# Cross-attention and experts: VectorE's exp as a row of five operations a step, and the next first tile's scores behind the second tile's sums

## The diff under test

ScalarE takes the lone block of every sixth step (33 of 200) instead of every tenth (20). Six of VectorE's seven operations for a lone block stand in one row for all steps, and each step runs the next five of that row behind its own read of the bank (L794 or the copy); before, a step ran all six for its blocks, or the last three where it copied. The exps have four buffers for each tile instead of three, and the integer part two instead of one. On TensorE the second tile's sums come one step later (three steps behind instead of two) and stand ahead of the next first-tile scores, which now come last, next to the following lone scores. The switch of pairs moves from the second step of a pair to the third, where two first-tile sums in a row wait for the copy of bank 7, ahead of the next first-tile scores.

```diff
-    return g % 10 == 6
+    return g % 6 == 5
...
-        probs = sb("probs", [P, 6 * UNITS * BANK])
-        probs_a = [probs[:, k * UNITS * BANK:(k + 1) * UNITS * BANK] for k in range(3)]
-        probs_b = [probs[:, k * UNITS * BANK:(k + 1) * UNITS * BANK] for k in range(3, 6)]
+        probs = sb("probs", [P, 8 * UNITS * BANK])
+        probs_a = [probs[:, k * UNITS * BANK:(k + 1) * UNITS * BANK] for k in range(4)]
+        probs_b = [probs[:, k * UNITS * BANK:(k + 1) * UNITS * BANK] for k in range(4, 8)]
...
-        whole = free[:, 0:BANK].bitcast(I32)
+        whole = [free[:, (7 * k) * BANK:(7 * k + 1) * BANK].bitcast(I32) for k in range(2)]
...
+            def in_row(n):
+
+                k, at = divmod(n, 6)
+                new, old = k < len(lone), k > 0
+                if at == 0 and old:
+                    term(k - 1, 2, 0)
+                elif at == 1 and new:
+                    fraction(k)
+                elif at == 2 and old:
+                    term(k - 1, 1, 1 if new else 0)
+                elif at == 3 and new:
+                    exponent(k)
+                elif at == 4 and old:
+                    finish(k - 1, 1 if new else 0)
+                elif at == 5 and new:
+                    term(k, 3, 0, first=True)
...
-            old = None
             for g in range(ALL_STEPS):
                 u, s = divmod(g, STEPS)
-                k = len(made)
                 if act_takes(g):
                     dve.wait_ge(lone_scored, g + 1)
-                    nc.vector.tensor_copy(probs_b[g % 3][:, 3 * BANK:4 * BANK], banks[:, 4, :]).then_inc(lone_taken, 1)
-                    if old is not None:
-                        for d in (2, 1):
-                            term(k - 1, d, 0)
-                        finish(old, k - 1, 0)
-                    new = None
+                    nc.vector.tensor_copy(probs_b[g % 4][:, 3 * BANK:4 * BANK], banks[:, 4, :]).then_inc(lone_taken, 1)
                 else:
                     whole_part(g)
-                    if old is not None:
-                        term(k - 1, 2, 0)
-                    fraction(g, k)
-                    if old is not None:
-                        term(k - 1, 1, 1)
-                    exponent(k)
-                    if old is not None:
-                        finish(old, k - 1, 1)
-                    term(k, 3, 0, first=True)
-                    made.append(g)
-                    new = g
-                old = new
-                if s == 1 and u:
-                    take_sums(u - 1)
+                for n in range(5 * g, 5 * g + 5):
+                    in_row(n)
+                    if n == 5 * g + 2 and s == 2 and u:
+                        take_sums(u - 1)
...
-            for g in range(ALL_STEPS + 2):
+            for g in range(ALL_STEPS + 3):
                 u, s = divmod(g, STEPS)
                 if g < ALL_STEPS:
                     if g:
                         pe.wait_ge(b_done, g)
                     score_lone(g)
 
-                swap = s == 1 and 0 < u < PAIRS
-                if swap:
-                    sums_b(g - 2)
+                new_pair = s if 0 < u < PAIRS else None
+                if new_pair == 2:
+                    sums_b(g - 3)
                     sums_rest(u - 1)
-                elif 1 <= g <= ALL_STEPS:
+                elif new_pair != 1 and 1 <= g <= ALL_STEPS:
                     if g == ALL_STEPS:
                         pe.wait_ge(a_done, g)
                     sums_a(g - 1)
                 if g < ALL_STEPS:
                     pe.wait_ge(lone_taken, g + 1)
                     score_b(g)
+                if new_pair == 2:
+                    pe.wait_ge(o_copied, u)
+                    sums_a(g - 2)
+                    sums_a(g - 1)
+                elif g >= 3:
+                    if g > ALL_STEPS:
+                        pe.wait_ge(b_done, g - 2)
+                    sums_b(g - 3)
                 if g + 1 < ALL_STEPS:
                     pe.wait_ge(a_done, g + 1)
                     score_a(g + 1)
-                if swap:
-                    pe.wait_ge(o_copied, u)
-                    sums_a(g - 1)
-                elif g >= 2:
-                    if g >= ALL_STEPS:
-                        pe.wait_ge(b_done, g - 1)
-                    sums_b(g - 2)
             sums_rest(PAIRS - 1)
```

More of the change, by code:

```diff
@@ L576, in exp_lone @@
                 act.wait_ge(lone_taken, g + 1)
-                lone = probs_b[g % 3][:, 3 * BANK:4 * BANK]
+                lone = probs_b[g % 4][:, 3 * BANK:4 * BANK]
                 nc.scalar.activation(lone, lone, ACT.Exp, scale=EXP_SCALE).then_inc(lone_exp, 1)
@@ L584, in _ @@
                 act.wait_ge(a_scored, 4 * (g + 1))
-                nc.scalar.activation(probs_a[g % 3].rearrange("p (b n) -> p b n", n=BANK), banks[:, 0:4, :], ACT.Exp,
+                nc.scalar.activation(probs_a[g % 4].rearrange("p (b n) -> p b n", n=BANK), banks[:, 0:4, :], ACT.Exp,
                                      scale=EXP_SCALE).then_inc(a_done, 1)
@@ L589, in _ @@
                 act.wait_ge(b_scored, 3 * (g + 1))
-                nc.scalar.activation(probs_b[g % 3][:, 0:3 * BANK].rearrange("p (b n) -> p b n", n=BANK),
+                nc.scalar.activation(probs_b[g % 4][:, 0:3 * BANK].rearrange("p (b n) -> p b n", n=BANK),
                                      banks[:, 4:7, :], ACT.Exp, scale=EXP_SCALE).then_inc(b_done, 1)
@@ L787, in _, with fraction @@
             nc.vector.memset(wo_last, 0.0).then_inc(wo_last_zeroed, 1)
-            made = []
+            lone = [g for g in range(ALL_STEPS) if not act_takes(g)]
             def whole_part(g):
+                k = lone.index(g)
                 dve.wait_ge(lone_scored, g + 1)
-                nc.vector.tensor_scalar(whole, banks[:, 4, :], EXP_BIAS, 0.0, ALU.add, ALU.max).then_inc(lone_taken, 1)
-            def fraction(g, k):
-                dve.wait_ge(lone_taken, g + 1)
+                nc.vector.tensor_scalar(whole[k % 2], banks[:, 4, :], EXP_BIAS, 0.0, ALU.add, ALU.max)\
+                  .then_inc(lone_taken, 1)
+            def fraction(k):
+                dve.wait_ge(lone_taken, lone[k] + 1)
                 links[0] += 1
-                nc.vector.tensor_scalar(frac_i[k % 2], whole, MANT, UNIT_EXP, ALU.bitwise_and, ALU.bitwise_or)\
+                nc.vector.tensor_scalar(frac_i[k % 2], whole[k % 2], MANT, UNIT_EXP, ALU.bitwise_and, ALU.bitwise_or)\
                   .then_inc(vchain, 1)
@@ L803, in exponent @@
                 links[0] += 1
-                nc.vector.tensor_scalar(expo_i[k % 2], whole, EXPO, None, ALU.bitwise_and).then_inc(vchain, 1)
+                nc.vector.tensor_scalar(expo_i[k % 2], whole[k % 2], EXPO, None, ALU.bitwise_and).then_inc(vchain, 1)
             def term(k, d, behind, first=False):
@@ L811, in term, with finish @@
                                                ALU.add, ALU.mult).then_inc(vchain, 1)
-            def finish(g, k, behind):
+            def finish(k, behind):
                 dve.wait_ge(vchain, links[0] - behind)
-                nc.vector.scalar_tensor_tensor(probs_b[g % 3][:, 3 * BANK:4 * BANK], poly[k % 2], EXP_D[0], expo[k % 2],
-                                               ALU.add, ALU.mult).then_inc(lone_done, 1)
+                nc.vector.scalar_tensor_tensor(probs_b[lone[k] % 4][:, 3 * BANK:4 * BANK], poly[k % 2], EXP_D[0],
+                                               expo[k % 2], ALU.add, ALU.mult).then_inc(lone_done, 1)
+            def in_row(n):
[13 more added lines that the diff above has]
+                    term(k, 3, 0, first=True)
             def take_sums(u):
@@ L873, in _ @@
                           .then_inc(attn_ready, 1)
[L874 to L877, removed]
+            for n in range(5 * ALL_STEPS, 6 * len(lone) + 6):
+                in_row(n)
             take_sums(PAIRS - 1)
@@ L1101, in sums_a @@
                     k = 2 * c + hh
-                    unit_sums(unit, u, 2 * s, probs_a[g % 3][:, k * BANK:(k + 1) * BANK], first=s == 0)
+                    unit_sums(unit, u, 2 * s, probs_a[g % 4][:, k * BANK:(k + 1) * BANK], first=s == 0)
             B_AT = {0: 1, 1: 2, 2: 0, 3: 3}
@@ L1116, in sums_b @@
                     k = B_AT[unit]
-                    unit_sums(unit, u, 2 * s + 1, probs_b[g % 3][:, k * BANK:(k + 1) * BANK])
+                    unit_sums(unit, u, 2 * s + 1, probs_b[g % 4][:, k * BANK:(k + 1) * BANK])
             def sums_rest(u):
```

## The computation

```python
logits = jnp.einsum('bhqd,bhkd->bhqk', q * SCALE, k)      # 16 heads, 1024 queries, 6404 keys
logits = jnp.where(mask[:, None, None, :], -jnp.inf, logits)
attn = jax.nn.softmax(logits, axis=-1)
out = jnp.einsum('bhqk,bhkd->bhqd', attn, v)
```

## Baseline

| | before |
|---|---|
| time, median of 3 runs | 967.32 us (965.25 to 968.64) |
| profiled execution, its span | 968.4 us, 966.6 us |
| PE busy | 799.0 us (83%) |
| DVE (VectorE) busy | 813.9 us (84%) |
| ACT (ScalarE) busy | 708.8 us (73%) |
| chain that ended last | DVE 68%, PE 16%, ACT 10% |
| granted TensorE clock, 150 to 850 us | 0.98 to 1.00 |

### One profiled run, no edit

The page is one execution under the profiler, slowest core; times in us unless marked ns, Lnnn a source line. Parts: engine busy times, 40 slices in busy tenths (PEclk is TensorE's granted clock), DMA queues, the critical chain, the costliest instruction groups (busy, mean ns, idle before and its releaser), DMA issues.

```text
span 966.6 us, 13994 instructions
## 1 busy us (share of the span) xinstructions
PE 799.0 (83%) x5549; PEld 212.8 (22%) x5549; DVE 813.9 (84%) x1668; ACT 708.8 (73%) x511; POOL 35.8 (4%) x59
## 2 busy tenths in 40 slices
PE   3770688888888888888888888888888888869998
PEld 2450111111111111111111111111111111136665
DVE  5890499989998999899989999998999899965444
ACT  1460588988997988898888988988989889912221
POOL 3460000000000000000000000000000000000000
PEclk9995799999999999999999999999999999977999
DMA  9463300010001000100000010001000001000000
GB/s 187 116 159 106 106 16 1 1 54 2 1 1 55 1 2 8 48 1 2 25 31 1 1 35 21 1 1 50 6 1 2 4 1 39 1 0 12 22 33 22
DMA packets 23277, 28.44 MB, mean 29 GB/s; under 512 B 4767, under 2 KB 18819, under 8 KB 22415
## 3 DMA queue, kind: packets, MB, share of 16 engines
q1 hardware_dynamic: 16495, 24.18, 8.6%
q10 hardware_dynamic: 6720, 3.41, 2.0%
HBM read 19.95 MB, written 6.90 MB: 28 GB/s over the span
## 4 chain that ended last, share of the span: by engine, by line
DVE 68%; PE 16%; ACT 10%; DMA 2%; SPq 2%; ACTq 1%; issue 1%; DVEq 0%
DVE ctx_in L810 30%; DVE ctx_in L794 10%; DVE probs L815 10%; DVE ctx_in L804 6%; DVE ctx_in L799 6%; ACT probs L590 5%; PE banks L1208 3%; PE banks L1200 3%; PE banks L1202 3%; ACT probs L585 3%; PE banks L1064 2%; DMA kparts_dram<-probs 2%; PE banks L1094 2%; ACTq L517 1%; DVE probs L836 1%
## 5 line engine op out<-in xcount | busy, mean ns | idle before, releaser
L1094 PE MATMUL banks<-probs,v_all 128*9 128x512 f32 x3200 | 421.1, 599 | 13.6 <-DVE ctx_in L822 10.6
L585 ACT ACTIVATE probs<-banks 128x2048 f32<-128x2048 f32 x200 | 374.7, 1874 | 0.0
L810 DVE SCALAR_TENSOR_TENSOR ctx_in<-ctx_in 128x512 f32<-128x512 f32 x540 | 367.9, 681 | 1.5
L590 ACT ACTIVATE probs<-banks 128x1536 f32<-128x1536 f32 x200 | 290.3, 1451 | 85.0 <-PE banks L1064 83.9
L1064 PE MATMUL banks<-qaug,kaug 52*128 52x512 bf16 x1600 | 250.3, 384 | 93.9 <-DVE ctx_in L794 43.9
L794 DVE TENSOR_SCALAR ctx_in<-banks 128x512 int32<-128x512 f32 x180 | 122.8, 682 | 76.7 <-PE banks L1064 76.7
L1064 PEld LDWEIGHTS banks<-qaug,kaug 52*128 52x128 bf16 x1600 | 66.9, 93 | 484.0 <-ACT probs L590 206.8
L815 DVE SCALAR_TENSOR_TENSOR probs<-ctx_in 128x512 f32<-128x512 f32 x180 | 122.8, 682 | 0.7
L1094 PEld LDWEIGHTS banks<-probs,v_all 128*9 128x9 f32 x3200 | 47.7, 88 | 146.0 <-issue 127.8
L799 DVE TENSOR_SCALAR ctx_in<-ctx_in 128x512 int32<-128x512 int32 x180 | 75.3, 418 | 0.7
L804 DVE TENSOR_SCALAR ctx_in<-ctx_in 128x512 int32<-128x512 int32 x180 | 75.1, 417 | 0.0
(11 more groups left out here) (138 smaller groups left out, 290.9 us busy)
## 6 DMA issues: line engine op xcount, KB each, us to landing
kparts_dram<-probs SPq DMA_DIRECT2D x12, 384.0 KB, 8.0
kaug<-kparts_dram SPq DMA_DIRECT2D x14, 300.2 KB
ctx_in<-ctx ACTq DMA_DIRECT2D x4, 832.0 KB, 18.2
kaug<-kparts_dram SPq DMA_DIRECT2D x14, 200.1 KB
nT<-w_up SPq DMA_DIRECT2D x8, 256.0 KB, 2.6
qaug<-qparts_dram SPq DMA_DIRECT2D x12, 128.0 KB
kaug<-kparts_dram SPq DMA_DIRECT2D x14, 100.1 KB
wdown<-w_down SPq DMA_DIRECT2D x1, 1024.0 KB, 8.5
```

What stands on the lines that cost most here:

```text
L585: nc.scalar.activation(probs_a[g % 3].rearrange("p (b n) -> p b n", n=BANK), banks[:, 0:4, :], ACT.Exp, scale=EXP_SCALE).then_inc(a_done, 1)
L590: nc.scalar.activation(probs_b[g % 3][:, 0:3 * BANK].rearrange("p (b n) -> p b n", n=BANK), banks[:, 4:7, :], ACT.Exp, scale=EXP_SCALE).th ...
L810: nc.vector.scalar_tensor_tensor(poly[k % 2], frac[k % 2] if first else poly[k % 2], EXP_D[d], frac[k % 2], ALU.add, ALU.mult).then_inc(vc ...
L1094: return nc.tensor.matmul(banks[32 * unit:32 * unit + VW, 7, :], v_all[:, tile, 2 * u + unit // QC, :], unit_probs, start=first, stop=Fals ...
```

## Expected

The loop from ScalarE's second exp through TensorE's scores and sums was to bound steps, 3.34 us with the extra exp; 967 - 56 (steps) + 11 (7 switches, 4 uneven rows and late scores) = 922 us, range 904 to 944.

## Timing with the edit

Faster: a run takes 4.0% less time than it did.

The kernel after took 927.26 us (median of 4 runs, 925.07 to 934.64) against 967.58 us for the kernel before beside it: ratio of the means 0.960, 95% interval 0.9544 to 0.9656. The forecast was 922 us, in a range of 904 to 944.

The account below looks back on a forecast made before the run.

Parts of the forecast that it names:

- The switch of pairs: Attention stage, between pairs of heads: step grows from 5.34 to an estimated 6 us, 7 us lost in all.
- VectorE's exp chain: VectorE in the attention stage: 3.68 us between exponentials started in a row bounds most steps before the change.
- The next limit: ScalarE's second exp, TensorE's lone scores, sums, remaining scores, back to ScalarE: 3.29 us a step.
- the extra exp: ScalarE taking a lone tile: adds 0.34 us once in six steps, giving 3.34 us a step.
- uneven VectorE rows and late first-tile scores: Attention steps on VectorE and TensorE: may take another 4 us of the saving.
- the rival of the prediction: First-tile scores behind sums delay ScalarE's first exp 0.4 us every step: 3.74 us a step, 998 us; slower given 0.04.

## Review

### Why the prediction was right

**Main cause: VectorE's exp chain no longer sets most steps, and it takes the row and the share together.** Before, VectorE needed 3.68 us from one lone tile's exp to the next, and that was the length of most of the 200 attention steps. After, six steps in a row take 3.39 us each on average, and 37.1 us of the kernel's gain lie in the 170 ordinary steps, those outside the start and the switches of pairs. With the row of VectorE's operations and the new order of TensorE, but ScalarE's share as before, the kernel took 946.20 us and the ordinary steps 598.1 us in place of 616.2. With the larger share as well it took 927.26 us, and the ordinary steps 579.1 us: 19 us that the share brings behind the row. With the share alone raised the kernel took 966.05 us against 967.34 (no difference that can be measured); its ordinary steps were 5.6 us shorter, and longer switches, three of them with TensorE's clock at its lower level (1.2 GHz) for 3.4 us, took most of that back. The share needs the row: what VectorE gains in a copy step it can only use if work of other steps can be moved there. In the kernel with the share alone VectorE's busy time fell by 33 us and its waiting for lone scores rose by 28 us. The new order alone took 978.43 us, so it is not the cause. The row was not timed without the fourth buffer for the exps and the second tile's later sums, nor these two by themselves.

The Trainium skill, Perfetto Trace Analysis, section Optimizing Scalar/DVE Operations, says that where VectorE is saturated, handing some work to ScalarE may make sense. Here that handing over, by itself, brought 5.6 us in the ordinary steps and 1.3 us of 967 in all, within the noise; the trace bears the advice out in full only once the rest was spread, with 19 us.

**The next limit was found from the steps in which VectorE had slack: right.** The prediction read 3.29 us for the loop from ScalarE's second exp over TensorE's lone scores and sums and back, and 0.34 us for the extra exp. Measured after: 3.26 us for steps that only the loop holds, 3.62 us for the step with the extra exp. With a polynomial term left out, VectorE fell to 5% of the chain that ended last, and the steps that hold no extra exp and do not follow one took 3.26 to 3.28 us as a rule; the lone scores started 0.05 us behind the end of ScalarE's second exp, which released them. The loop is not far above ScalarE's own work: a step behind a switch in which it does not wait takes 3.10 us. In the step with the extra exp ScalarE does not wait at all.

**What was given back in the steps: right in kind, too small.** The prediction had steps of 3.34 us and 4 us in all for uneven VectorE rows and late first-tile scores. Measured, six steps took 20.32 us, 3.39 a step, 9 us over 200 steps. Two parts show: VectorE still lengthens two steps of six (3.34 and 3.40 us, which went to 3.28 us with a term less), 0.18 us in six steps or 6 us in 200; and behind ScalarE's extra exp a step takes 3.44 us, which went to 3.28 us when the first-tile scores were put back ahead of the sums, 5 us in 200. Loop steps of 3.26 us instead of 3.29 take a little off. That term of the sum, 4 us where 9 were measured, is the one that was set too small.

**The switch of pairs: right in kind, too large.** The prediction set a step of 6 us in place of 5.34, from lone score to lone score, and 7 us lost over seven switches, as first-tile scores stand behind two sums. They do: ScalarE waits 1.82 us for them behind 1.91 us of sums. In the prediction's measure the same switch takes 5.77 us, and the step behind it is longer as well. The price of 5.34 us was read at one switch and held for four of seven; the other three took 1.0 to 1.9 us more, one of them with TensorE's clock at its lower level for 3.4 us. Over three steps each, the seven switches took 88.2 us before and 87.6 after. Against ordinary steps of 3.62 and 3.39 us that is about 4 us lost and not 7. Steps that lost 5 us more and switches that lost 3 us less than was said offset each other in part, so that the median came within 5 us of the forecast is partly luck.

**The order costs time, as the rival of the prediction said, but not in every step.** The way to end slower was that first-tile scores behind the sums delay ScalarE's first exp by 0.4 us in each step and make each step so much longer. The first exp is late in nearly every step that holds no extra exp: it starts 1.49 to 1.52 us behind the second exp, where it started 1.35 us behind it with the scores ahead of the sums, so by about 0.16 us. But there the second exp then has less to wait for (it starts 1.77 us behind the first instead of 1.93), and the step stays at 3.26 to 3.28 us. Only behind the extra exp, where the second exp starts 1.92 us behind the first all the same, does the step grow, to 3.44 us, and at the switches. With the scores put back ahead of the sums, and all else as after, the kernel took 918.08 us: this part of the change takes back 9 us of what the others bring.

### What to carry to other kernels

When an engine has work tied to each step, taking a part of it away in some steps helps only if the rest can flow into the room; look at whether its wait grows by what its busy time falls. Read the next limit from steps in which the present one has slack: here 3.29 us in one kind of step was enough to price the kernel after. And when a change has several parts, time them apart: one of three here cost 9 us, and one was worth next to nothing by itself and 19 us behind another. When a part seems to bring nothing, look at the granted clock beside the steps before calling it worthless.

### What was not expected of the hardware

A VectorE operation that waits for the one directly ahead of it starts later than one whose input is older. Timeline of VectorE in the kernel after:

```profile
508.09 0.69 DVE L813 SCALAR_TENSOR_TENSOR ctx_in<-ctx_in 128x512 f32<-128x512 f32 x1
508.69 0.42 DVE L807 TENSOR_SCALAR ctx_in<-ctx_in 128x512 int32<-128x512 int32 x1
...
510.95 1.41 DVE L813 SCALAR_TENSOR_TENSOR ctx_in<-ctx_in 128x512 f32<-128x512 f32 x2
512.27 0.42 DVE L802 TENSOR_SCALAR ctx_in<-ctx_in 128x512 int32<-128x512 int32 x1
```

One term takes 0.60 us from start to start (508.09 to 508.69), two dependent ones 1.32 us (510.95 to 512.27), so the wait costs 0.12 us. The prediction had allowed for this; its size is what the trace adds. The Trainium skill, VectorE: DVE Perf Modes, section The DRAIN you can't avoid, tells of eight copies in 13.88 us whether a semaphore stands behind each or only behind the last. That is a case of setting semaphores; it has none of an operation that waits for the one directly ahead. In this trace such an operation starts 0.12 us later than one that does not, and operations without such a wait start 0.08 to 0.09 us before the profiled end of the one ahead (0.60 us apart at a duration of 0.68 to 0.69 us).
